# Skip term on GpSimd and VectorE, causal mask by a relu and a triangle, in a Mamba block with attention and experts

## The edit

`args` loses its mask matmul and builds the exponent with the opposite sign; ScalarE applies a relu to it in PSUM and takes exp with scale -1. VectorE multiplies the B C product in pV by the triangle `upto` before `mask` uses it. `intra` loses its skip matmuls; GpSimd writes D times `xh` into `y`, ScalarE scales the `inter` result per head in its bank (`grown`, 8 small instructions for each chunk), and VectorE adds the two in `between`. The normalization of attention's `pr` moves from GpSimd to VectorE. The first layer norm's statistics move to a stage A0 one pass earlier, and DMAs on SyncE are reordered.

```diff
-MAIN = Schedule([0, 1, 2, 3, 7, 8, 9], UNITS)
+MAIN = Schedule([0, 1, 2, 3, 4, 8, 9, 10], UNITS)
...
 def args(p, r):
-    nc.tensor.matmul(pY[:, half_, :], ident_h[:], future[:]...to_broadcast([P, 4, P]), start=True, stop=False)
-    nc.tensor.matmul(pY[:, half_, :], cumT_h[rows, :], less_of[...]..., start=False, stop=False)
+    nc.tensor.matmul(pY[:, half_, :], cumT_h[rows, :], head_of[...]..., start=True, stop=False)
     for i in range(4):
-        mm = nc.tensor.matmul(pY[...], head_of[...], cumT_h[rows, :], start=False, stop=(i == 3))
+        mm = nc.tensor.matmul(pY[...], less_of[...], cumT_h[rows, :], start=False, stop=(i == 3))
 def intra(r, out):
     for b in range(XB):
-        nc.tensor.matmul(out[:, b * P:(b + 1) * P], xhT[:, b, r, :], skip[:, b, :], start=True, stop=False)
         for hd in (2 * b, 2 * b + 1):
...
 def decays(p, r):                                      # ScalarE
-    return nc.scalar.activation(em[:, r, :, :]..., pY[...], ACT.Exp)
+    nc.scalar.activation(fall, fall, ACT.Relu).then_inc(fall_ok, 1)
+    act.wait_ge(fall_ok, p.prev(A2, 2, r + 1))
+    return nc.scalar.activation(em[:, r, :, :]..., fall, ACT.Exp, scale=-1.0)
+def grown(p, r, bank):                                 # ScalarE
+    act.wait_ge(inter_ps, p.prev(A2, 2, r + 1))
+    act.wait_ge(ex_ok, p.now(A2))
+    for hd in range(NH):
+        ins = nc.scalar.activation(bank[:, hd * HD:(hd + 1) * HD], bank[...], ACT.Copy, scale=ex[:, 1, r, hd:hd + 1])
+    ins.then_inc(inex_ok, 1)
...
     decays(p, 1).then_inc(exp_ok, 1)
+    grown(p, 0, pW)
...
     values(p, 0, pY[:, 1, 0:DM])
+    grown(p, 1, pV)
...
 def between(p, r, bank):                               # VectorE
-    v.tensor_tensor(yr, bank..., ex[:, 1, r, :]..., ALU.mult).then_inc(yin_ok, 1)
+    v.tensor_tensor(y[:, r, :], bank, y[:, r, :], ALU.add).then_inc(yin_ok, 1)
...
+    v.tensor_tensor(pV[:, 0:2 * P]..., pV[:, 0:2 * P]..., upto[:]...to_broadcast([P, 2, P]), ALU.mult).then_inc(past_ok, 1)
...
     total(p)
+    v.tensor_tensor(pr[:], pr[:], rden[:]..., ALU.mult).then_inc(pr_ok, 1)
...
+    pool.wait_ge(yT_ps, p.now(A3))                     # GpSimd
+    g.tensor_tensor(y[:, :, :]..., xh[:, :, :]..., d_skip[:]...to_broadcast([P, 2, NH, HD]), ALU.mult).then_inc(skip_ok, 1)
...
-    g.tensor_tensor(pr[:], pr[:], rden[:]..., ALU.mult).then_inc(pr_ok, 1)
```

More of the change, by code:

```diff
@@ L51 @@
 SORTED = TILES + EXP
-NEG = -1.0e30
 CUM = 2 * P
@@ L105, in tick @@
     def tick(self, per, n=0):
-        return self._hold(("tick", per, n), lambda u: u * per + n, per * (max(self.schedule.lags) + self.schedule.units))
+        return self._hold(("tick", per, n), lambda u: (u - self.schedule.lags[1]) * per + n, per * (max(self.schedule.lags) + self.schedule.units))
     def prev(self, lag, per=1, n=0):
@@ L115, in prev @@
         return self._hold((lag, per, n), lambda u: (u - lag) * per + n, per * self.schedule.units)
-MAIN = Schedule([0, 1, 2, 3, 7, 8, 9], UNITS)
-A1, A2, A3, B1, B2, B3, B4 = MAIN.lags
+MAIN = Schedule([0, 1, 2, 3, 4, 8, 9, 10], UNITS)
+A0, A1, A2, A3, B1, B2, B3, B4 = MAIN.lags
 TILE_PAIRS = SORTED // 2
@@ L172, in program @@
         ident_h = sb("ident_h", [P, P], BF16)
-        future = sb("future", [P, P], BF16)
         half = sb("half", [P, 6])
@@ L186, in program @@
         pool_held, dve_held = sb("pool_held", [P, 24]), sb("dve_held", [P, 24])
-        skip_of, skip = sb("skip_of", [P, XB]), sb("skip", [P, XB, P])
         table = sb("table", [P, 1])
@@ L320, in program @@
         consts, prep, zeroed = sem("consts"), sem("prep"), sem("zeroed")
-        alog_e, skip_ok = sem("alog_e"), sem("skip_ok")
+        alog_e, skip_ok, inex_ok = sem("alog_e"), sem("skip_ok"), sem("inex_ok")
         xa_in, xr_in, x1r_in, x1_out, h_out = (sem(n) for n in ("xa_in", "xr_in", "x1r_in", "x1_out", "h_out"))
@@ L333, in program @@
         DECAY = 2
-        parts = sem("parts")
+        parts, fall_ok, past_ok = sem("parts"), sem("fall_ok"), sem("past_ok")
         SPLIT = 5
@@ L454, in body @@
             def body(p):
-                if p.runs(A1) and p.first > A1:
-                    sp.wait_ge(xn_ok, p.prev(A1))
-                    sp.dma_start(xa[:], x_unit(x_v, p.unit(A1))).then_inc(xa_in, 16)
+                if p.runs(B4):
+                    sp.wait_ge(hb_ok, p.now(B4))
+                    sp.dma_start(x_unit(h_v, p.unit(B4)), h[:]).then_inc(h_out, 16)
                 if p.runs(A3):
@@ L466, in body @@
                     sp.dma_start(x1r[:], x_unit(x1_v, p.unit(B3))).then_inc(x1r_in, 16)
+                if p.runs(A0) and p.first > A0:
+                    sp.wait_ge(xn_ok, p.now(A1))
+                    sp.dma_start(xa[:], x_unit(x_v, p.unit(A0))).then_inc(xa_in, 16)
                 if p.runs(A3):
@@ L469, in body @@
                     sp.dma_start(x_unit(x1_v, p.unit(A3)), x1[:]).then_inc(x1_out, 16)
-                if p.runs(B4):
-                    sp.wait_ge(hb_ok, p.now(B4))
-                    sp.dma_start(x_unit(h_v, p.unit(B4)), h[:]).then_inc(h_out, 16)
             MAIN.run(sp, body)
@@ L505, in _ @@
             pe.wait_ge(prep, 1)
-            pe.wait_ge(skip_ok, 2)
             def args(p, r):
@@ L512, in args @@
                     first = r * NH + 4 * half_
-                    nc.tensor.matmul(pY[:, half_, :], ident_h[:], future[:].unsqueeze(1).to_broadcast([P, 4, P]),
+                    nc.tensor.matmul(pY[:, half_, :], cumT_h[rows, :], head_of[rows, first:first + 4].unsqueeze(2).to_broadcast([PARTS * HEADS, 4, P]),
                                      start=True, stop=False, skip_group_check=True)
-                    nc.tensor.matmul(pY[:, half_, :], cumT_h[rows, :], less_of[rows, first:first + 4].unsqueeze(2).to_broadcast([PARTS * HEADS, 4, P]),
-                                     start=False, stop=False, skip_group_check=True)
                     for i in range(4):
-                        mm = nc.tensor.matmul(pY[:, half_, i * P:(i + 1) * P], head_of[rows, first + i:first + i + 1].to_broadcast([PARTS * HEADS, P]),
+                        mm = nc.tensor.matmul(pY[:, half_, i * P:(i + 1) * P], less_of[rows, first + i:first + i + 1].to_broadcast([PARTS * HEADS, P]),
                                               cumT_h[rows, :], start=False, stop=(i == 3), skip_group_check=True)
@@ L526, in intra @@
                 for b in range(XB):
-                    nc.tensor.matmul(out[:, b * P:(b + 1) * P], xhT[:, b, r, :], skip[:, b, :], start=True, stop=False, skip_group_check=True)
                     for hd in (2 * b, 2 * b + 1):
                         mm = nc.tensor.matmul(out[:, hd * HD:(hd + 1) * HD], em[:, r, hd, :],
-                                              dtx[:, r, hd * HD:(hd + 1) * HD], start=False, stop=True, skip_group_check=True)
+                                              dtx[:, r, hd * HD:(hd + 1) * HD], start=True, stop=True)
                 return mm
@@ L808, in decays @@
                 act.wait_ge(intra_ps, p.prev(A2, 2))
-                return nc.scalar.activation(em[:, r, :, :].rearrange("p h t -> p (h t)"), pY[:, :, :].rearrange("p a t -> p (a t)"), ACT.Exp)
+                fall = pY[:, :, :].rearrange("p a t -> p (a t)")
+                nc.scalar.activation(fall, fall, ACT.Relu).then_inc(fall_ok, 1)
+                act.wait_ge(fall_ok, p.prev(A2, 2, r + 1))
+                return nc.scalar.activation(em[:, r, :, :].rearrange("p h t -> p (h t)"), fall, ACT.Exp, scale=-1.0)
             def norm_rows(out, x, shift, factor):
@@ L815, in norm_rows @@
                 return ins
+            def grown(p, r, bank):
+                act.wait_ge(inter_ps, p.prev(A2, 2, r + 1))
+                act.wait_ge(ex_ok, p.now(A2))
+                for hd in range(NH):
+                    ins = nc.scalar.activation(bank[:, hd * HD:(hd + 1) * HD], bank[:, hd * HD:(hd + 1) * HD], ACT.Copy, scale=ex[:, 1, r, hd:hd + 1])
+                ins.then_inc(inex_ok, 1)
             def values(p, r, bank):
@@ L994, in body @@
                     values(p, 0, pY[:, 1, 0:DM])
+                if p.runs(A2):
+                    grown(p, 1, pV)
                 if p.runs(B3):
@@ L1079, in _ @@
             dve.wait_ge(alog_e, 1)
-            v.tensor_copy(skip_of[0:HD, :], d_skip[0:HD, 0:NH:2])
-            v.tensor_copy(skip_of[HD:P, :], d_skip[HD:P, 1:NH:2]).then_inc(skip_ok, 1)
             v.tensor_scalar(neg_a[:], neg_a[:], -1.0, None, ALU.mult).then_inc(route, 1)
@@ L1085, in _ @@
             dve.wait_ge(consts, 1)
[L1086 to L1089, removed]
             for c in range(KC):
@@ L1121, in mask @@
                 dve.wait_ge(exp_ok, p.prev(A2, 2, r + 1))
-                dve.wait_ge(bc_ps, p.now(A2))
+                dve.wait_ge(past_ok, p.now(A2))
                 v.tensor_tensor(em[:, r, :, :], em[:, r, :, :], pV[:, r * P:(r + 1) * P].unsqueeze(1).to_broadcast([P, NH, P]),
@@ L1140, in between @@
             def between(p, r, bank):
[L1142 to L1147, removed]
```

(23 more changed lines are left out.)

## What the kernel has to compute

```python
xh = silu(conv(x_ssm)).reshape(batch, L, N_HEADS, HEAD_DIM)
dt = softplus(dt_raw + dt_bias)
dA = exp(-exp(A_log) * dt)
dtx = dt[..., None] * xh
def step(h, inp):
    dA_t, dtx_t, B_t, C_t = inp
    h = h * dA_t[:, :, None, None] + dtx_t[..., None] * B_t[:, :, None, :]
    return h, einsum('bhpn,bhn->bhp', h, C_t)
_, ys = scan(step, h0, xs)
y = ys + D[None, None, :, None] * xh          # the skip term
y = y * silu(z)
```

## The kernel as it stood

| what | value |
|---|---|
| time, median of 3 runs (lowest to highest) | 1721.51 us (1721.41 to 1723.97) |
| the profiled execution's own time, its span | 1722.12 us, 1720.4 us |
| busy in the span: PE, DVE, POOL, ACT | 1537.5, 1308.7, 1178.5, 929.1 us |
| chain that ended last: PE, DVE, ACT, POOL | 83%, 5%, 4%, 2% |
| one steady pass, from the B C product at 625.89 us to that at 664.06 us | 38.17 us |

### One profiled run, no edit

How to read it: one execution, slowest core, us unless ns; L and a number is a source line. 1 busy time by engine, 2 the same in 40 slices (tenths; PEclk the granted TensorE clock), 3 DMA queues, 4 the chain that set the end, 5 groups by cost and what they waited for, 6 DMA issues and landing times.

```text
span 1720.4 us, 29915 instructions
## 1 busy us (share of the span) xinstructions
PE 1537.5 (89%) x8190; PEld 1164.0 (68%) x8190; DVE 1308.7 (76%) x2609; ACT 929.1 (54%) x1668; POOL 1178.5 (69%) x1366
## 2 busy tenths in 40 slices
PE   2999999999999999999999999999799934888881
PEld 2677667777777777777777777777579933666661
DVE  2455459888888888888888888888867745577775
ACT  2565566666566666665666666665421202455553
POOL 3344448878777778887777788878765616477764
PEclk9899999999999999999999999999899965999996
DMA  3001000010110000111101001110000022234421
GB/s 112 13 19 38 18 18 25 26 32 31 53 38 30 30 30 30 30 32 56 34 30 30 30 30 30 36 55 25 25 31 24 25 110 68 71 109 126 123 96 42
DMA packets 55739, 78.18 MB, mean 45 GB/s; under 512 B 6477, under 2 KB 48128, under 8 KB 55296
## 3 DMA queue, kind: packets, MB, share of 16 engines
q1 hardware_dynamic: 46496, 50.17, 9.1%
q0 software_dynamic: 9184, 27.28, 5.1%
HBM read 52.00 MB, written 26.35 MB: 46 GB/s over the span
## 4 chain that ended last, share of the span: by engine, by line
PE 83%; DVE 5%; issue 4%; ACT 4%; POOL 2%; DMA 1%; SPq 0%; ACTq 0%; DVEq 0%; POOLq 0%
PE pZ L500 7%; PE pX L679 7%; PE pX L500 7%; PE pY L500 6%; PE pZ L529 5%; PE pY L547 5%; PE pW L500 5%; PE pX L764 4%; PE pY L764 4%; PE pZ L527 4%; PE pZ L588 3%; PE pW L690 3%; PE pZ L534 3%; PE pY L491 2%; PE pY L515 2%
## 5 line engine op out<-in xcount | busy, mean ns | idle before, releaser
L425 POOL TENSOR_TENSOR spread<-qkv,pr 128x2048 f32<-128x2048 f32 x52 | 235.3, 4525 | 9.8 <-POOL pr L1658 9.3
L1175 DVE SCALAR_TENSOR_TENSOR pX<-xs,conv_w,pX 128x256 f32<-128x256 f32 x384 | 162.4, 484 | 43.1 <-ACT pX L969 41.9
L1103 DVE TENSOR_TENSOR spread<-qkv 128x2048 f32 (+1 forms) x64 | 152.4, 2382 | 11.4 <-issue 11.4
L1117 DVE TENSOR_REDUCE cx<-spread 128x256 f32<-128x2048 f32 x52 | 118.6, 2281 | 42.7 <-POOL spread L425 42.7
L1110 DVE TENSOR_REDUCE sc<-spread 128x128 f32<-128x2048 f32 x64 | 146.4, 2288 | 2.2
L529 PE MATMUL pZ<-dtx,em 128*128 128x64 f32 x1024 | 142.5, 262 | 0.0
L1639 POOL TENSOR_TENSOR dtx<-xh,dt 128x512 f32<-128x512 f32 x64 | 78.0, 1239 | 90.7 <-ACT xh L928 90.7
L529 PEld LDWEIGHTS pZ<-dtx,em 128*128 128x128 f32 x1024 | 134.9, 192 | 0.0
L679 PE MATMUL pX<-xnT,w_in 128*128 128x256 f32 x512 | 120.6, 390 | 2.0 <-ACT xnT L944 2.0
L500 PE MATMUL pY<-w_qkv,xbT 128*128 128x256 f32 (+1 forms) x376 | 120.5, 457 | 1.4 <-ACT xbT L887 1.4
L500 PE MATMUL pZ<-w_out,yT 128*128 128x256 f32 x512 | 117.9, 384 | 1.1 <-ACT yT L846 1.1
(11 more groups left out here) (339 smaller groups left out, 4161.8 us busy)
## 6 DMA issues: line engine op xcount, KB each, us to landing
xa<-in_x SPq DMA_DIRECT2D x32, 256.0 KB, 2.8
xr<-in_x SPq DMA_DIRECT2D x32, 256.0 KB, 3.2
rows_d<-x SPq DMA_DIRECT2D x32, 256.0 KB, 2.2
x1r<-rows_d SPq DMA_DIRECT2D x32, 256.0 KB, 3.1
rows_d<-h SPq DMA_DIRECT2D x32, 256.0 KB, 2.2
qkv<-in_w SPq DMA_DIRECT2D x2, 2048.0 KB, 9.9
w_in<-in_w_in SPq DMA_DIRECT2D x1, 1288.0 KB, 5.5
out<-y,idx POOLq DMA_INDIRECT x71, 2.5
```

The costliest lines, as they stand in the source:

```text
L425: engine.tensor_tensor(into[:, r, :, :].rearrange("p (h d) s -> p h d s", d=AD), vals[:, ring_of(p.unit(B2)), :, :].rearrange("p o (h d) s ...
L1103: v.tensor_tensor(prod[:, r, :, :], qk[:, group_of(p.unit(B2)), DM:2 * DM], qk[:, slot_of(p.unit(B2), r), 0:DM].to_broadcast([P, ROWS, DM] ...
L1117: v.tensor_reduce(cx[:, r, :], weigh[:, r, :, :], AX.X, ALU.add).then_inc(cx_ok, 1)
L1175: ins = v.scalar_tensor_tensor(xT_v[:, b, :, :], xs[:, b, :, k:k + P], conv_w[:, b, k:k + 1], xT_v[:, b, :, :], ALU.mult, ALU.add)
```

## Measured

The kernel needs nearly the same time, 0.22% more.

The changed kernel takes 1725.23 us (median; 1721.9 to 1729.38) beside 1722.32 us (1720.44 to 1724.06) for the kernel before on the same chip: 1.0022 times as long, 95% interval 1.0014 to 1.003. It is slower by 0.2%.

What follows compares the result with a forecast made beforehand. TensorE was taken to bound the steady loop at 38.17 us a pass; losing 3.4 us, less a third of the saving to waits, it would settle near 36. Saving 2.1 us over 32 passes, 68 us, gave 1654 us, between 1614 and 1705.

Steps and rivals of the forecast that it cites:

- TensorE is the bound of the steady loop, and loses 3.4 us of a pass: Steady loop: TensorE is busy throughout; dropping 4 mask and 8 skip matmuls a pass would leave it 34.8 us of 38.17.
- The pass settles near 36 us, a third of the saving lost to waits: Steady pass: waits between nearly full TensorE and VectorE give back a third of the saving, leaving 2.1 us a pass.
- VectorE reaches 34.6 us of a pass, 0.35 for each of its two new operations: VectorE in a steady pass: triangle and normalization, about 0.35 us each, raise it from 33.9 us, as full as TensorE.
- The saving holds for 32 passes: Whole run: the 2.1 us saved per pass was counted over 32 passes, 68 us in all.
- The other side, ScalarE's order: ScalarE ahead of pY, pW, pV: 0.5 us scalings and late banks make the pass 39 us; slower by over 0.2%: 0.13.
- the 0.25 to 0.35 of the forecast: ScalarE's 16 small scalings a pass: estimated at 0.25 to 0.35 us, since 16 columns take 0.21 us.

## Looking back

### Why the prediction was wrong

The forecast was 1654 us, a gain of 68; measured was a loss of 0.2%. The main cause is the relu on ScalarE. It stands between TensorE's exponent and the exp, scalings and copies that TensorE and VectorE wait for: with the relu left out alone (later tokens then not masked in the exponent) the kernel took 1672.95 us instead of 1725.23, 52 us less. With the mask put back on the matmul, so without relu and triangle, and the rest as changed, it took 1698.03 us: the mask half of the change costs 27 us, and without it the change is a gain of 24. Then comes an order on SyncE: with the store of `h` put back behind the load of `x1r`, in the drain alone, the kernel took 1712.33 us, 13 us less. Each was undone by itself; relu and order together were not.

- **TensorE is the bound of the steady loop, and loses 3.4 us of a pass.** Right for the kernel before. By the starts of its groups TensorE lost 3.18 us, 1.79 for the skip term and 1.39 for the mask. But the pass went only from 38.17 to 37.22 us.
- **The pass settles near 36 us, a third of the saving lost to waits.** This term was mis-sized: 2.2 of the 3.18 us were lost, over two thirds. Without the relu the pass was 36.05 us. With the mask back on the matmul and the skip term as changed it was 37.11. So in the steady loop the change without its mask half brings 1.06 us, and the mask half costs 0.11: it frees 1.39 us of TensorE and gives it all back, the relu alone costing 1.17.
- **VectorE reaches 34.6 us of a pass, 0.35 for each of its two new operations.** Too low: 35.1 us. The triangle took 0.42 us, and the normalization of `pr` 0.93, because it starts under GpSimd's new skip product and ends only behind it; without the relu it started later under the same product and took 0.46. Putting it back on GpSimd changed nothing (1724.76 us), since another subtraction on VectorE then grew from 0.43 to 1.30 us. So how much of the steady loop's loss is VectorE's fullness and how much its waits for ScalarE (0.95 us of a pass in two places) stays open.
- **The saving holds for 32 passes.** This step failed most: the fill and the drain of the pipeline were put at the steady pass's gain, without a look at what bounds them. Only 24 passes are steady, and they gave 24.2 us. The fill became 14.2 us longer and the drain 16.1, which is 6.1 us more in all for the profiled execution.
- **The fill.** After the change it isn't bound by TensorE's work (70.5 of 80 us busy between 60 and 140 us) but by a chain in which ScalarE stands, and the relu lengthens the chain: without it the fill was 24.6 us shorter, 10.4 less than before the change, and with the mask back on the matmul 20.8 shorter. The waits also lowered TensorE's granted clock, to 0.83 of full speed between 60 and 140 us, where it had 1.00 before and 0.96 without the relu. Two passes hold 13.4 of the 14.2 us, 63.1 us before and 76.5 after. Without the relu they took 64.1; with the relu, and dead matmuls that held the clock at 1.00, 66.1. So most of what these two lost came by the clock, and most of its fall by the relu. The dead matmuls cost 7.9 us again in the six passes behind, so they are no remedy, and how the whole fill divides between clock and chain stays open.
- **The drain.** The reorder on SyncE was in the diff, and the prediction did not weigh it. The store of `h` waits for GpSimd's last addition, the load of `x1r` is issued behind it, and ScalarE and then TensorE wait for the load: over seven drain passes ScalarE stood idle 56.1 us ahead of the normalization that reads `x1r`, 2.1 before. With the order put back there the drain took 157.1 us, before the change 157.0. With dead matmuls in the drain the clock was at 1.00 and the drain only 2.5 us shorter, so the clock is not its cause.
- **The other side, ScalarE's order: relu, exp and scalings in one line, at 0.5 us a scaling a pass of 39 us and 1748 us.** The line was the right place to look and the size was off. A scaling costs 0.215 us, less than the 0.25 to 0.35 of the forecast too, and the pass got shorter; the line costs the most where the forecast had not looked, in the fill.

### What to carry to other kernels

Multiply a saving per pass by the steady passes alone, and judge the fill and the drain by themselves: there the chain from engine to engine counts, and an operation on an engine with much idle time can still stand in that chain. Read the reorderings of a diff as closely as its arithmetic, and ask of each queue which wait the next transfer now stands behind. Work given to a second engine should be priced by what runs beside it, not by its shape alone.

### What the runs showed of the hardware

An operation of VectorE on two SBUF inputs took two to three times as long when it began early under one of GpSimd. Timelines of POOL and DVE, kernel after:

```profile
610.54 1.90 POOL L1650 TENSOR_TENSOR y<-xh,d_skip 128x1024 f32<-128x1024 f32 x1
611.79 0.93 DVE L1278 TENSOR_TENSOR pr<-pr,rden 128x256 f32<-128x256 f32 x1
```

And the kernel without the relu:

```profile
612.12 1.90 POOL L1648 TENSOR_TENSOR y<-xh,d_skip 128x1024 f32<-128x1024 f32 x1
613.84 0.47 DVE L1276 TENSOR_TENSOR pr<-pr,rden 128x256 f32<-128x256 f32 x1
```

Take the ends: GpSimd's product ends at 612.44 and VectorE's at 612.72, and in the second kernel at 614.02 and 614.31. VectorE's started 0.65 us before the other's end in the one and 0.18 in the other, and it ended 0.28 and 0.29 us behind it: so it ended at the same distance behind GpSimd's product wherever it began, which fits an operation that can't go on until that product is done. With `pr` back on GpSimd, the subtraction of the same shape, 0.43 us in the changed kernel, took 1.30 us where it began 0.01 us behind the start of a GpSimd product. The Trainium skill, "SBUF — State Buffer", section "Who interferes with whom", says that a VectorE instruction with two SBUF inputs and a GpSimd instruction that reads SBUF shut each other out, the second waiting until the first is done; the trace agrees, with those 0.28 and 0.29 us.

The other surprise is the clock in the fill. For the most part an operation added on ScalarE, and not the work taken off TensorE, lowered TensorE's granted clock there: between 60 and 140 us it was 1.00 before and 0.83 on average after the change (so part of that stretch at 1.2 rather than 2.4 GHz), with 77.90 and 70.53 of 80 us busy. With the same matmuls in a pass but without the relu it was 0.96, with 74.03 us busy. And more work on TensorE made passes shorter: with dead matmuls added, which held the clock at 1.00, two passes took 66.1 us instead of 76.5.
